# Gated linear attention: moving masked copies, relus and a normalisation from VectorE to ScalarE, gates into PSUM, and x by a transfer within SBUF

## The chip, the core and the metric

The kernel runs on one core of a Trainium2 chip. The core has engines that run side by side, each with its own queue of instructions: TensorE (PE: matmuls, and PEld: its weight loads), VectorE (DVE), ScalarE (ACT), GpSimd (POOL) and SyncE (SP), which only issues transfers here. They wait for each other through semaphores. The metric is the device time of one execution in microseconds, the median of several runs.

## The reference

The whole program is a decoder of two layers: attention, cross attention and experts, each followed by a residual and a normalisation, over 32 blocks of 128 tokens with 256 features. The change lies in the first attention of the first layer only, a gated linear attention with 16 heads of 16 features:

```python
q = (x @ Wq.T).reshape(b, s, N_HEADS, D_HEAD)      # k and v likewise
q = elu(q * SCALE) + 1.0
k = elu(k) + 1.0
gate = sigmoid(x @ Wg.T + bg)
def step(S, inp):
    S = g_t[:, :, None, None] * S + k_t[..., :, None] * v_t[..., None, :]
    y_t = einsum('bhi,bhij->bhj', q_t, S)
...
x = layernorm(x + y @ Wo.T)
```

Each of the 32 blocks is a sequence of its own. The layer norm has no weights: it subtracts the mean and multiplies by one over the root of the variance plus 1e-5.

## The kernel before

**Tiling.** The work goes by pairs of blocks, 16 pairs (p = 0 to 15) of 256 tokens; a pair is 128 partitions x 512 values in most tiles. Every float32 matrix is split into a float16 high part and a float16 low part, and each product is made of three matmuls (`product`, L215). So most results are read twice: ScalarE makes the high copy, VectorE or GpSimd the low part.

**Four halves.** The attention of a pair is done in four parts, called half 0 to 3 in the code (two groups of 8 heads for each of 2 blocks). For each, TensorE spreads the gates (`spread_gates`, tile GB) and makes the scores (`scores`, tile S); VectorE turns the gates into products of gates with a scan (tile decay, L578) and multiplies them onto the scores (tile att, L584); ScalarE makes att's high part (`att_hi`, L472) and GpSimd its low part (`att_lo`, L409); TensorE multiplies by v (`values`, tile O).

**Features of the next pair.** In the step of pair p the features of pair p + 1 are made. proj_q fills PSUM tile MQ, ScalarE takes exp, VectorE a relu (L538), and `min(exp, 1) + relu` gives qfeat (L542), which is elu + 1. Its high part is q_hi (L545), and q_heads_hi are four copies of that in which all but one quarter of the heads are zero (`mask_heads`, L282: a multiplication with a column of 0 and 1). GpSimd makes the low part and its four masked copies. k goes the same way without masks (MK, L551, L554). Gates: proj_g, ScalarE's tanh (L467), then four small operations on VectorE (`gates`), of which the last, gate_parts (L570), packs high and low part.

**Tail of earlier pairs.** Pair p - 1's output is transposed (`transpose_ctx`, tile MT), multiplied by Wo (`output`, MT), and added to x (`residual`, L138); bn_stats gives mean and variance, GpSimd the inverse root (`tail_rstd`, tiles vare and rstd). Pair p - 2 is normalised on VectorE (`tail_apply`, tile xn, L165), copied by ScalarE into the kept x (`tail_copy_x`, L177), transposed by TensorE (`tail_transpose`, L184), and its transpose cut into xT_hi by ScalarE (L191) and xT_lo by VectorE (L196).

**Order.** Every engine's order is written out by hand in its own `step`, and each runs its list in order: an instruction that waits holds all behind it. `over_pairs_deep` calls the steps: pairs 0 and 1, a loop over pairs 2 to 13, pairs 14 and 15. `more` says that a next pair exists, `before` how many earlier pairs have a tail. On VectorE the middle of the list reads

```python
half(p, 1)
feature_q(p + 1, 1 - u)
tail_xT_low(dve, mem, tl, p - 2, MT[:])
feature_k(p + 1, 1 - u)
half(p, 2)
```

MQ, MK, MT, GB and S exist once each, so proj_v waits until q's features are made, proj_g until k's are, and a scan's end frees GB for the next.

Of the kernel before, what the change touches and what calls it, by code (L numbers as in the profile page):

```python
# [8 lines left out]
ALU = mybir.AluOpType  # L9
# [3 lines left out]
P = 128  # L13
D = 256
# [96 lines left out]
class Tail:  # L111
# [4 lines left out]
    def __init__(self, sem, sb):  # L116
        self.r = sb("r", [P, 2, D])
        self.stats = sb("stats", [P, 2, 6])
        self.moments = sb("moments", [P, 2, 2])
        self.vare = sb("vare", [P, 2])  # L120
        self.rstd = sb("rstd", [P, 2])
        self.xn = sb("xn", [P, 2, D])
        self.y_done = sem("y_done")
        self.r_done = sem("r_done")
        self.moments_done = sem("moments_done")
        self.vare_done = sem("vare_done")
        self.rstd_done = sem("rstd_done")
        self.xn_done = sem("xn_done")
        self.x_stored = sem("x_stored")
        self.xT_done = sem("xT_done")  # L130
        self.xT_high = sem("xT_high")
        self.xT_low = sem("xT_low")
# [17 lines left out]
def tail_rstd(pool, mem, tl, p):  # L150

    after(pool, tl.moments_done, 2 * p + 2)
    pool.tensor_tensor(tl.vare[:], tl.moments[:, :, 1], mem.eps, ALU.add)\
        .then_inc(tl.vare_done, 1)
    after(pool, tl.vare_done, p + 1)
    pool.tensor_tensor(tl.rstd[:], tl.vare[:], mem.neg_half, ALU.pow).then_inc(tl.rstd_done, 1)


def tail_apply(dve, tl, p, r, xn_used):
# [145 lines left out]
def gated_attention(nc, mem, spare_rows, x, xT0, wq, wk, wv, wo, wg, bg, diagonals_in, head_rows_in):  # L305


    with ExitStack() as ctx:
# [13 lines left out]
        q_heads = [parts(sb, f"q_heads{u}", [P, HG, DB, PT]) for u in range(2)]  # L322
        k_T = [parts(sb, f"kT{u}", [P, DB, PT]) for u in range(2)]
        v_cut = [parts(sb, f"v{u}", [P, 2, D]) for u in range(2)]
        gtanh, gate = sb("gtanh", [GROWS, 2, P]), sb("gate", [GROWS, 2, P])
        gate_hi = sb("gate_hi", [GROWS, 2, P], F16)
        gate_parts = [sb(f"gate_parts{u}", [GROWS, 2, P], F16) for u in range(2)]
        decay = [sb(f"decay{n}", [P, HH, P]) for n in range(2)]
# [10 lines left out]
        MQ = ps("MQ", [P, 2, PT])  # L339
        MK = ps("MK", [P, 2, PT])  # L340
        MT = ps("MT", [P, 2, PT])

        consts_loaded = sem("consts_loaded")
        xt_loaded = [sem(f"xt_loaded{u}") for u in range(2)]
# [18 lines left out]
        @block.sync  # L363
        def _(sp):
            def load_xt(p, k, u):
                after(sp, x_low, p - 1)
                sp.dma_start(xt[u][:], xT0[:, :, pair_tokens(p)]).then_inc(xt_loaded[u], 16)

            def step(p, k, u, before, more):
                after(sp, tl.r_done, p - 1)  # L370
                sp.dma_start(xb[u][:], x[:, pair_tiles(p), :]).then_inc(xb_loaded[u], 16)
                if more >= 2:
                    load_xt(p + 2, k + 1, u)

            load_xt(0, 0, 0)
            w.load(sp, WQ, wq)
            w.load(sp, WK, wk)
            sp.dma_start(b_g[:], bg).then_inc(consts_loaded, 16)
            mem.load_constants(sp, consts_loaded)
            w.load(sp, WV, wv)  # L380
            w.load(sp, WG, wg)
            sp.dma_start(head_rows[:], head_rows_in).then_inc(consts_loaded, 16)
            sp.dma_start(diagonals[:], diagonals_in).then_inc(consts_loaded, 16)
            load_xt(1, 0, 1)
            w.load(sp, WO, wo)
            over_pairs_deep(sp, step)
            sp.wait_ge(zero_stored, 16 * len(spare_rows))

        @block.gpsimd
        def _(pool):  # L390
# [21 lines left out]
            def step(p, k, u, before, more):  # L412
                att_lo(p, 0)
                if more:
                    q_lo(p + 1, 1 - u)
                att_lo(p, 1)
                if more:
                    k_lo(p + 1, 1 - u)
                att_lo(p, 2)
                if more:  # L420
                    split_q(p + 1, 1 - u)
                if more >= 2:
                    x_lo(p + 2, u)
                if before:
                    tail_rstd(pool, mem, tl, p - 1)
                att_lo(p, 3)

            w.low(pool, WQ)
# [8 lines left out]
            w.low(pool, WO)  # L437
            x_lo(1, 1)
            over_pairs_deep(pool, step)
            tail_rstd(pool, mem, tl, NP - 1)  # L440

        @block.scalar
        def _(act):
# [5 lines left out]
            def exp_q(p):  # L449
                after(act, q_done, p + 1)  # L450
                act.activation(qexp[:], MQ[:], ACT.Exp, scale=HEAD_SCALE).then_inc(qexp_done, 1)

            def exp_k(p):
                after(act, k_done, p + 1)
                act.activation(kexp[:], MK[:], ACT.Exp).then_inc(kexp_done, 1)

            def k_hi(p, u):
                after(act, kfeat_done, p + 1)
# [23 lines left out]
            def step(p, k, u, before, more):  # L482
                att_hi(p, 0)
                if before:
                    copy_o(p - 1, 1)
                if more:
                    exp_q(p + 1)
                if before >= 2:
                    tail_copy_x(act, mem, tl, p - 2)
                att_hi(p, 1)  # L490
                if more:
                    exp_k(p + 1)
                if before >= 2:
                    tail_xT_high(act, mem, tl, p - 2, MT[:])
                if before:
                    ctxT_hi(p - 1)
                if more:
                    k_hi(p + 1, 1 - u)
                    tanh_g(p + 1)
                copy_o(p, 0)  # L500
                att_hi(p, 2)
                if more:
                    v_hi(p + 1, 1 - u)
                att_hi(p, 3)
                if more >= 2:
                    x_hi(p + 2, k + 1, u)
# [5 lines left out]

            w.high(act, WV)
            exp_k(0)
            k_hi(0, 0)
            w.high(act, WG)
            act.wait_ge(half_bg_done, 1)
# [6 lines left out]
                act.dma_start(rows, zero_rows[:, 0:rows.shape[1]]).then_inc(zero_stored, 16)  # L524
            over_pairs_deep(act, step)
            copy_o(NP - 1, 1)
            tail_copy_x(act, mem, tl, NP - 2)
            tail_xT_high(act, mem, tl, NP - 2, MT[:])
            ctxT_hi(NP - 1)
            tail_copy_x(act, mem, tl, NP - 1)  # L530
            tail_xT_high(act, mem, tl, NP - 1, MT[:])

        @block.vector
        def _(dve):

            def feature_q(p, u):
                after(dve, qexp_done, p + 1)
                dve.tensor_scalar(qrelu[:], MQ[:], HEAD_SCALE, 0.0, ALU.mult, ALU.max)\  # L538
                    .then_inc(qrelu_done, 1)
                after(dve, qrelu_done, p + 1)  # L540
                after(dve, heads_low, p)
                dve.scalar_tensor_tensor(qfeat[:], qexp[:], 1.0, qrelu[:], ALU.min, ALU.add)\  # L542
                    .then_inc(qfeat_done, 1)
                after(dve, qfeat_done, p + 1)
                dve.tensor_copy(q_cut.hi[:], qfeat[:]).then_inc(q_high, 1)  # L545
                after(dve, q_high, p + 1)
                mask_heads(dve, mem.half_mask, q_heads[u].hi, q_cut.hi, heads_high)

            def feature_k(p, u):
                after(dve, kexp_done, p + 1)  # L550
                dve.tensor_scalar(krelu[:], MK[:], 0.0, None, ALU.max).then_inc(krelu_done, 1)  # L551
                after(dve, krelu_done, p + 1)
                after(dve, k_low, p)
                dve.scalar_tensor_tensor(kfeat[:], kexp[:], 1.0, krelu[:], ALU.min, ALU.add)\  # L554
                    .then_inc(kfeat_done, 1)
# [5 lines left out]
            def gates(p, u):  # L561

                after(dve, gtanh_done, p + 1)
                dve.tensor_scalar(gate[:], gtanh[:], 0.5, 0.5, ALU.mult, ALU.add).then_inc(gate_done, 1)
                after(dve, gate_done, p + 1)
                dve.memset(gate[:, :, 0:1], 0.0).then_inc(gate0_done, 1)
                after(dve, gate0_done, p + 1)
# [21 lines left out]

            def residual(p, k, u):  # L590
                dve.wait_ge(xb_loaded[u], 16 * (k + 1))
                tail_residual(dve, tl, p, MT[:], xb[u][:])
                tail_stats(dve, tl, p, tl.r)

            def step(p, k, u, before, more):
                half(p, 0)
                if before >= 2:
                    tail_apply(dve, tl, p - 2, tl.r, tl.x_stored)
                half(p, 1)
                if more:  # L600
                    feature_q(p + 1, 1 - u)
# [20 lines left out]
            gates(0, 0)  # L622
            v_lo(0, 0)
            over_pairs_deep(dve, step)
            tail_apply(dve, tl, NP - 2, tl.r, tl.x_stored)
            tail_xT_low(dve, mem, tl, NP - 2, MT[:])
            ctxT_lo(NP - 1)
            residual(NP - 1, NP // 2 - 1, 1)
            tail_apply(dve, tl, NP - 1, tl.r, tl.x_stored)
            tail_xT_low(dve, mem, tl, NP - 1, MT[:])  # L630

        @block.tensor
        def _(pe):
# [4 lines left out]
                project_T(pe, MQ, w.cut[WQ], blocks_of(xc[u])).then_inc(q_done, 1)  # L638

            def proj_k(p, u):  # L640
                after(pe, gtanh_done, p)
                project_T(pe, MK, w.cut[WK], blocks_of(xc[u])).then_inc(k_done, 1)

            def proj_v(p, u):
# [20 lines left out]
            def scores(p, n, u):  # L665
                h = 4 * p + n
                blk, tok = n % 2, slice((n // 2) * P, (n // 2 + 1) * P)
                after(pe, heads_high, p + 1)
                after(pe, heads_low, p + 1)
                after(pe, k_low, p + 1)  # L670
                after(pe, att_done, h)
                scores_by_half(pe, S, k_T[u], q_heads[u], blk, tok).then_inc(s_done, 1)
# [1717 lines left out]
```

## Time and profile before

| | us |
|---|---|
| median of 3 runs | 2850.75 |
| lowest and highest | 2847.87, 2858.95 |
| the profiled execution | 2849.2 |
| its span, first to last instruction | 2847.4 |
| busy in the span: PE, PEld, DVE, ACT, POOL | 2052.5, 1652.6, 1840.6, 1129.9, 1298.8 |
| mean granted TensorE clock | 0.834 of full speed |

The busy times are averages over stages with different limits; the gated attention is one of them, about a sixth of the span. In a row of the timeline stand the start, the time taken, the engine, the line, the operation, out<-in with shapes, the count of instructions that the row joins, and in brackets the engine's idle time before it with the instruction that ended it. Consecutive rows of one engine can overlap by some 0.1 us. Matmuls are pipelined, so the times of single matmuls add up to more than they take.

### The profile page before, as it was taken

To read this page: it belongs to the slowest core of one execution; us is meant where nothing else is said; L and a number is where in the kernel's file an instruction comes from. 1 tells how busy PE (TensorE), PEld (TensorE's weight loads), DVE (VectorE), ACT (ScalarE), POOL (GpSimd) and SP (SyncE) were. 2 spreads that over 40 slices of the span, in tenths; PEclk is the share of its full clock that TensorE was granted. 3 is DMA by queue.
4 is the path that set the end of the run, shared out by engine and by line. 5 is a ranking of instruction groups with operands and counts; after the bars stand their busy time and mean duration, and the time that the engine had idled before them with its cause. 6 is when DMAs were issued, how large, how long until landed. Compare 5 with 4: busy or idle time off the path is not lost. (4 is left out here: it accounts for less than half of the span.)

```text
span 2847.4 us, 60714 instructions
## 1 busy us (share of the span) xinstructions
PE 2052.5 (72%) x21300; PEld 1652.6 (58%) x21301; DVE 1840.6 (65%) x3208; ACT 1129.9 (40%) x1880; POOL 1298.8 (46%) x1140
## 2 busy tenths in 40 slices
PE   5666666487877127999999999947757788711585
PEld 3444444365655016999999999936635666511474
DVE  6999998478886794434444434356647888756554
ACT  2333323255554213444444444434425555420343
POOL 4555454345443643545454545432124554450464
PEclk7677677689997558999999999968979999855798
DMA  2000000100000642333232323230010000051120
GB/s 65 16 22 15 15 22 8 34 13 11 14 8 1 207 149 39 49 50 48 49 49 49 50 48 50 43 72 12 0 33 13 12 11 11 1 177 61 54 70 26
DMA packets 94501, 119.35 MB, mean 42 GB/s; under 512 B 10620, under 2 KB 82943, under 8 KB 94400
## 3 DMA queue, kind: packets, MB, share of 16 engines
q0 software_dynamic: 31680, 48.25, 9.6%
q1 hardware_dynamic: 53920, 60.55, 6.8%
q10 hardware_dynamic: 8800, 9.18, 1.0%
q8 instruction: 66, 1.08, 0.2%
q14 instruction: 35, 0.29, 0.0%
HBM read 77.56 MB, written 42.21 MB: 42 GB/s over the span
## 5 line engine op out<-in xcount | busy, mean ns | idle before, releaser
L1673 POOL DMA_INDIRECT x_kept<-L_y,L_token x142 | 251.1, 1769 | 353.7 <-DVE L_gate L1788 234.5
L1782 DVE TENSOR_TENSOR L_hT_lo<-L_h,L_hT_hi 128x512 f16<-128x512 f32 x330 | 228.6, 693 | 227.1 <-ACT L_hT_hi L1748 227.1
L219 PE MATMUL L_YB<-L_down_hi,L_hT_hi 128*128 x1320 | 360.7, 273 | 15.3 <-DVE L_r L1807 14.1
L219 PE MATMUL L_HB<-L_xT_hi,L_up_hi 128*128 128x256 f16 x1320 | 361.6, 274 | 11.4 <-DVE L_xT_lo L1776 11.4
L220 PE MATMUL L_HB<-L_xT_lo,L_up_hi 128*128 128x256 f16 x1320 | 361.4, 274 | 0.0
L221 PE MATMUL L_HB<-L_xT_hi,L_up_lo 128*128 128x256 f16 x1320 | 361.2, 274 | 0.0
L220 PE MATMUL L_YB<-L_down_lo,L_hT_hi 128*128 x1320 | 360.5, 273 | 0.0
L221 PE MATMUL L_YB<-L_down_hi,L_hT_lo 128*128 x1320 | 360.5, 273 | 0.0
L1643 POOL DMA_INDIRECT L_rows<-gated_rows,L_token x188 | 188.1, 1001 | 189.5 <-SPq L1581 133.0
L1738 ACT ACTIVATE L_xT_hi<-L_XB 128x512 f16<-128x512 f32 x94 | 56.4, 600 | 471.9 <-PE L_XB L1692 323.2
L1747 ACT ACTIVATE L_h<-L_HB 128x512 f32<-128x512 f32 x330 | 196.5, 596 | 99.3 <-PE L_HB L221 90.0
L1827 DVE TENSOR_SCALAR L_y<-L_YB,L_gate 128x256 f32<-128x256 f32 x142 | 62.2, 480 | 250.7 <-PE L_YB L221 244.9
L1748 ACT ACTIVATE L_hT_hi<-L_HB 128x512 f16<-128x512 f32 x330 | 195.1, 591 | 0.0
L409 POOL TENSOR_TENSOR ga_attc_lo<-ga_att,ga_attc_hi 128x1024 f16<-128x1024 f32 x64 | 136.7, 2136 | 71.4 <-ACT ga_attc_hi L472 71.4
L219 PEld LDWEIGHTS L_YB<-L_down_hi,L_hT_hi 128*128 128x128 f16 x1320 | 129.4, 98 | 36.2 <-issue 21.2
L578 DVE TENSOR_TENSOR_SCAN ga_decay<-ga_GB,ga_diagonals 128x1024 f32<-128x1024 f32 x64 | 146.2, 2285 | 6.4 <-PE ga_GB L661 2.4
L219 PEld LDWEIGHTS L_HB<-L_xT_hi,L_up_hi 128*128 x1320 | 129.6, 98 | 30.8 <-issue 16.1
L221 PEld LDWEIGHTS L_HB<-L_xT_hi,L_up_lo 128*128 x1320 | 129.7, 98 | 15.6
L220 PEld LDWEIGHTS L_HB<-L_xT_lo,L_up_hi 128*128 x1320 | 129.7, 98 | 15.2
L220 PEld LDWEIGHTS L_YB<-L_down_lo,L_hT_hi 128*128 128x128 f16 x1320 | 129.3, 98 | 15.2 <-issue 0.2
L221 PEld LDWEIGHTS L_YB<-L_down_hi,L_hT_lo 128*128 128x128 f16 x1320 | 129.4, 98 | 14.9
L949 DVE TENSOR_REDUCE L0x_neg_max<-L0x_A 128x4 f16<-128x512 f32 x128 | 87.9, 686 | 48.3 <-PE L0x_A L1049 46.6
(450 smaller groups left out, 6405.7 us busy)
## 6 DMA issues: line engine op xcount, KB each, us to landing
gated_rows<-L_x ACTq DMA_DIRECT2D x2, 4224.0 KB, 17.0
x_kept<-L_x SPq DMA_DIRECT2D x2, 4096.0 KB, 14.6
r_raw<-in_L_ffn_up_w SPq DMA_DIRECT2D x16, 512.0 KB, 4.2
r_raw<-in_L_ffn_down_w SPq DMA_DIRECT2D x16, 512.0 KB, 4.4
r_raw<-in_L_ffn_W SPq DMA_DIRECT2D x16, 512.0 KB, 4.0
ga_xt<-in_xT SPq DMA_DIRECT2D x16, 256.0 KB, 2.9
ga_xb<-in_x SPq DMA_DIRECT2D x16, 256.0 KB, 2.8
L0x_ct<-in_ctxT SPq DMA_DIRECT2D x16, 256.0 KB, 2.7
```

Of the source, the lines that this page charges most:

```text
L219: pe.matmul(out, s_hi, m_hi, start=start, stop=False)
L220: pe.matmul(out, s_hi, m_lo, start=False, stop=False)
L221: return pe.matmul(out, s_lo, m_hi, start=False, stop=stop)
L409: pool.tensor_tensor(att_cut[n % 2].lo[:], att[n % 2][:], att_cut[n % 2].hi[:], ALU.subtract)\
L578: dve.tensor_tensor_scan(decay[n % 2][:].rearrange("p h t -> p (h t)"), GB[:].rearrange("p h t -> p (h t)"), diagonals[:].rearrange("p h t ...
L949: dve.tensor_reduce(neg_max[n % 2][:, 4 * a:4 * a + 4], A[:], AX.X, ALU.max, negate=True)\
L1643: pool.indirect_dma_start(rows[u][:, t, :], None, gated_rows, token(s, t)).then_inc(rows_loaded[u], 16)
L1673: pool.indirect_dma_start(x_rows, token(s, t), y[s % RING][:, t, :], None, compute_op=ALU.add).then_inc(added, 16)
L1747: act.activation(h32[g % 2][:], bank[:], gelu)
L1748: act.activation(hT[u % 2].hi[:, 2 * g:2 * g + 2, :], bank[:], gelu).then_inc(h_high, 1)
L1782: dve.tensor_tensor(hT[u % 2].lo[:, 2 * g:2 * g + 2, :], h32[g % 2][:], high, ALU.subtract)\
L1827: done = dve.tensor_scalar(y[u][:, t, :], YB[:, t, 0:D], gate[u][:, t, :], None, ALU.mult)
```

## The change

ScalarE gets, in the gated attention: the relus of q and k, straight from PSUM behind their exps; q_hi; the four masked copies of it (two behind exp_k of the next pair, two behind tanh); and the normalisation, as one activation for each block that multiplies by rstd and adds a shift. GpSimd computes the shift, minus mean times rstd (`tail_shift` for `tail_rstd`). The float32 gates lie in the unused half of PSUM tile MK instead of SBUF, so proj_k of the next pair waits for gate_parts. The copy of xn into the kept x is no longer ScalarE's: SyncE issues a transfer within SBUF.

```diff
+def tail_shift(pool, mem, tl, p):
+    after(pool, tl.moments_done, 2 * p + 2)
+    pool.tensor_tensor(tl.minus_mean[:], mem.zeros32[:, 0:2], tl.moments[:, :, 0], ALU.subtract)
+    tail_rstd(pool, mem, tl, p)
+    after(pool, tl.rstd_done, p + 1)
+    pool.tensor_tensor(tl.shift[:], tl.minus_mean[:], tl.rstd[:], ALU.mult).then_inc(tl.shift_done, 1)
+
+def tail_apply_act(act, tl, p):
+    after(act, tl.shift_done, p + 1)
+    after(act, tl.x_stored, 16 * p)
+    after(act, tl.xT_done, p)
+    for j in range(2):
+        act.activation(tl.xn[:, j, :], tl.r[:, j, :], ACT.Identity, bias=tl.shift[:, j:j + 1],
+                       scale=tl.rstd[:, j:j + 1]).then_inc(tl.xn_done, 1)
+
+def tail_send_x(sp, mem, tl, p):
+    after(sp, tl.xn_done, 2 * p + 2)
+    sp.dma_start(mem.x[:, pair_tiles(p), 0:D], tl.xn[:]).then_inc(tl.x_stored, 16)
...
-        gtanh, gate = sb("gtanh", [GROWS, 2, P]), sb("gate", [GROWS, 2, P])
+        gtanh = sb("gtanh", [GROWS, 2, P])
...
+        gate = MK[0:GROWS, 1, :].rearrange("g (j t) -> g j t", j=2)
...   SyncE, step(p)
                     load_xt(p + 2, k + 1, u)
+                if before >= 2:
+                    tail_send_x(sp, mem, tl, p - 2)
...   SyncE, after the steps
+            tail_send_x(sp, mem, tl, NP - 2)
+            tail_send_x(sp, mem, tl, NP - 1)
+            sp.wait_ge(tl.x_stored, 16 * NP)
...   GpSimd, step(p), and the same after the steps for NP - 1
-                    tail_rstd(pool, mem, tl, p - 1)
+                    tail_shift(pool, mem, tl, p - 1)
...   ScalarE
             def exp_q(p):
                 after(act, q_done, p + 1)
                 act.activation(qexp[:], MQ[:], ACT.Exp, scale=HEAD_SCALE).then_inc(qexp_done, 1)
+                act.activation(qrelu[:], MQ[:], ACT.Relu, scale=HEAD_SCALE).then_inc(qrelu_done, 1)
             def exp_k(p):
                 after(act, k_done, p + 1)
                 act.activation(kexp[:], MK[:], ACT.Exp).then_inc(kexp_done, 1)
+                act.activation(krelu[:], MK[:], ACT.Relu).then_inc(krelu_done, 1)
+            def q_hi(p):
+                after(act, qfeat_done, p + 1)
+                act.activation(q_cut.hi[:], qfeat[:], ACT.Copy).then_inc(q_high, 1)
+            def split_q(p, u, heads):
+                after(act, q_high, p + 1)
+                for h in heads:
+                    act.activation(q_heads[u].hi[:, h, :, :], q_cut.hi[:], ACT.Copy,
+                                   scale=mem.half_mask[:, h:h + 1]).then_inc(heads_high, 1)
...   ScalarE, step(p)
                 if more:
                     exp_q(p + 1)
                 if before >= 2:
-                    tail_copy_x(act, mem, tl, p - 2)
+                    tail_apply_act(act, tl, p - 2)
                 att_hi(p, 1)
                 if more:
                     exp_k(p + 1)
+                if more:
+                    q_hi(p + 1)
+                    split_q(p + 1, 1 - u, (0, 1))
                 if before >= 2:
                     tail_xT_high(act, mem, tl, p - 2, MT[:])
...
                     tanh_g(p + 1)
+                    split_q(p + 1, 1 - u, (2, 3))
                 copy_o(p, 0)
                 att_hi(p, 2)
...   ScalarE, before and after the steps
             exp_k(0)
+            q_hi(0)
+            split_q(0, 0, range(HG))
             k_hi(0, 0)
...
-            tail_copy_x(act, mem, tl, NP - 2)
+            tail_apply_act(act, tl, NP - 2)
...
-            tail_copy_x(act, mem, tl, NP - 1)
+            tail_apply_act(act, tl, NP - 1)
...   VectorE, feature_q, feature_k, gates, residual, step
-                dve.tensor_scalar(qrelu[:], MQ[:], HEAD_SCALE, 0.0, ALU.mult, ALU.max)\
-                    .then_inc(qrelu_done, 1)
...
+                after(dve, heads_high, HG * p)
                 dve.scalar_tensor_tensor(qfeat[:], qexp[:], 1.0, qrelu[:], ALU.min, ALU.add)\
                     .then_inc(qfeat_done, 1)
-                after(dve, qfeat_done, p + 1)
-                dve.tensor_copy(q_cut.hi[:], qfeat[:]).then_inc(q_high, 1)
-                after(dve, q_high, p + 1)
-                mask_heads(dve, mem.half_mask, q_heads[u].hi, q_cut.hi, heads_high)
...
-                dve.tensor_scalar(krelu[:], MK[:], 0.0, None, ALU.max).then_inc(krelu_done, 1)
...
-                dve.tensor_scalar(gate[:], gtanh[:], 0.5, 0.5, ALU.mult, ALU.add).then_inc(gate_done, 1)
+                dve.tensor_scalar(gate, gtanh[:], 0.5, 0.5, ALU.mult, ALU.add).then_inc(gate_done, 1)
...
                 dve.wait_ge(xb_loaded[u], 16 * (k + 1))
+                after(dve, tl.xn_done, 2 * p)
                 tail_residual(dve, tl, p, MT[:], xb[u][:])
...
                 half(p, 0)
-                if before >= 2:
-                    tail_apply(dve, tl, p - 2, tl.r, tl.x_stored)
                 half(p, 1)
...   TensorE
             def proj_k(p, u):
-                after(pe, gtanh_done, p)
+                after(pe, g_ready, p)
...
-                after(pe, heads_high, p + 1)
+                after(pe, heads_high, HG * (p + 1))
```

## Rows read from the trace of the kernel before

**Rows 1.** Busy time by stretch: time, PE, PEld, DVE, ACT, POOL, clock, DMA.

```profile
200.00:300.00 100.00, 67.91 (x697) 46.40 (x698) 90.13 (x98) 30.61 (x48) 50.84 (x44) 0.71 0.05 16
```

**Rows 2.** Timeline of VectorE, one step from 178.88 to 209.63.

```profile
178.88 2.29 DVE L578 TENSOR_TENSOR_SCAN ga_decay<-ga_GB,ga_diagonals 128x1024 f32<-128x1024 f32 x1
...
182.35 0.73 DVE L165 TENSOR_SCALAR ga_xn<-ga_r,ga_moments,ga_rstd 128x256 f32<-128x256 f32 x2
...
186.95 0.68 DVE L538 TENSOR_SCALAR ga_qrelu<-ga_MQ 128x512 f32<-128x512 f32 x1
...
188.39 0.43 DVE L545 CAST ga_q_hi<-ga_qfeat 128x512 f16<-128x512 f32 x1
188.85 4.00 DVE L282 TENSOR_SCALAR ga_q_heads_hi<-ga_q_hi,const 128x512 f16<-128x512 f16 x4
192.77 0.68 DVE L196 TENSOR_TENSOR L_xT_lo<-ga_MT,L_xT_hi 128x512 f32 x1
...
194.08 0.69 DVE L554 SCALAR_TENSOR_TENSOR ga_kfeat<-ga_kexp,ga_krelu 128x512 f32<-128x512 f32 x1
194.69 2.28 DVE L578 TENSOR_TENSOR_SCAN ga_decay<-ga_GB,ga_diagonals 128x1024 f32<-128x1024 f32 x1
...
199.50 2.30 DVE L570 SCALAR_TENSOR_TENSOR ga_gate_parts<-ga_gate_hi,const,ga_gate 64x256 f16<-64x256 f16 x1
...
207.31 0.69 DVE L138 TENSOR_TENSOR ga_r<-ga_MT,ga_xb 128x512 f32<-128x512 f32 x1 [0.86 <-PE ga_MT L221]
...
209.63 2.29 DVE L578 TENSOR_TENSOR_SCAN ga_decay<-ga_GB,ga_diagonals 128x1024 f32<-128x1024 f32 x1 [0.43 <-issue]
```

**Rows 3.** Lines L570 and L282 on VectorE: shortest, median, longest in ns.

```profile
L570 DVE SCALAR_TENSOR_TENSOR ga_gate_parts<-ga_gate_hi,const,ga_gate x16: 479/2296/2300, 26.2 to 476.5; 64x256 f16<-64x256 f16 x16
...
L282 DVE TENSOR_SCALAR ga_q_heads_hi<-ga_q_hi,const x64: 339/346/2204, 18.8 to 469.5; 128x512 f16<-128x512 f16 x64
```

**Rows 4.** Timeline of GpSimd, the same step.

```profile
178.98 0.20 POOL L153 TENSOR_TENSOR ga_vare<-ga_moments,const 128x2 f32<-128x2 f32 x1 [0.27 <-DVE ga_moments L147]
...
190.01 2.17 POOL L409 TENSOR_TENSOR ga_attc_lo<-ga_att,ga_attc_hi 128x1024 f16<-128x1024 f32 x1
...
199.40 2.12 POOL L409 TENSOR_TENSOR ga_attc_lo<-ga_att,ga_attc_hi 128x1024 f16<-128x1024 f32 x1 [2.33 <-ACT ga_attc_hi L472]
```

**Rows 5.** Timeline of ScalarE, the same step.

```profile
184.62 0.59 ACT L451 ACTIVATE ga_qexp<-ga_MQ 128x512 f32<-128x512 f32 x1
...
189.09 0.60 ACT L455 ACTIVATE ga_kexp<-ga_MK 128x512 f32<-128x512 f32 x1 [0.97 <-PE ga_MK L221]
189.59 0.59 ACT L191 ACTIVATE L_xT_hi<-ga_MT 128x512 f32 x1
...
196.77 0.47 ACT L467 ACTIVATE ga_gtanh<-ga_MK,ga_half_bg 64x256 f32<-64x256 f32 x1 [0.93 <-PE ga_MK L221]
197.14 0.36 ACT L476 ACTIVATE ga_ctxn<-ga_O 128x256 f32<-128x256 f32 x1
198.27 1.06 ACT L472 ACTIVATE ga_attc_hi<-ga_att 128x1024 f16<-128x1024 f32 x1 [0.76 <-DVE ga_att L584]
```

**Rows 6.** Timeline of TensorE, the same step.

```profile
185.63 0.88 PE L184 MATMUL ga_MT<-const,ga_xn 128*128 128x128 f32 x4
...
188.78 0.27 PE L221 MATMUL ga_MK<-ga_xc_hi,ga_w_lo 128*128 128x256 f16 x1
...
193.60 1.09 PE L693 MATMUL ga_MT<-const,ga_ctxn 128*128 128x128 f32 x4 [3.79 <-DVE L_xT_lo L196]
...
202.53 0.42 PE L220 MATMUL ga_MQ<-ga_w_lo,ga_xc_hi 128*128 128x256 f16 x1
```

**Rows 7.** Timeline of ScalarE in other stages: activations with column operands.

```profile
538.31 0.84 ACT L884 ACTIVATE L0x_q_hi<-L0x_MP,L0x_bq 128x256 f16<-128x256 f32 x2 [2.83 <-PE L0x_MP L221]
...
2677.73 1.09 ACT L1753 ACTIVATE L_y<-L_r,L_shift,L_rstd 128x256 f32<-128x256 f32 x2 [2.75 <-DVE L_shift L1820]
```

**Rows 8.** Transfers by issuing line: count, KB, median us to landing.

```profile
ga_xb<-in_x SPq DMA_DIRECT2D x16, 256.0 KB, 2.8
```

More of the change, by code:

```diff
@@ L128, in __init__ @@
         self.xn_done = sem("xn_done")
+        self.minus_mean, self.shift, self.shift_done = sb("minus_mean", [P, 2]), sb("shift", [P, 2]), sem("shift_done")
         self.x_stored = sem("x_stored")
@@ L439, in _ @@
             over_pairs_deep(pool, step)
-            tail_rstd(pool, mem, tl, NP - 1)
+            tail_shift(pool, mem, tl, NP - 1)
         @block.scalar
@@ L624, in _ @@
             over_pairs_deep(dve, step)
-            tail_apply(dve, tl, NP - 2, tl.r, tl.x_stored)
             tail_xT_low(dve, mem, tl, NP - 2, MT[:])
@@ L628, in _ @@
             residual(NP - 1, NP // 2 - 1, 1)
-            tail_apply(dve, tl, NP - 1, tl.r, tl.x_stored)
             tail_xT_low(dve, mem, tl, NP - 1, MT[:])
```

## The prediction

> **What bounds the kernel now.** I first asked each engine's busy time in stretches of the span. The gated attention is the first stage of the program, and in its middle VectorE is busy 90% of the time, TensorE 68%, GpSimd 51%, ScalarE 31% [rows 1]. That says where the work is, not which wait ends last, so I laid one pair's timeline out, engine by engine: the step that starts with the scan of half 0 at 178.88 and ends with that of the next pair at 209.63, 30.75 us later [rows 2]. I count from 178.88 below and call that moment 0.
>
> VectorE runs almost without a gap from 0 to 22 or so. Its long pieces there are the four masks (4.00) and, further on, gate_parts (2.30) [rows 2]. Neither is long by itself: one mask has taken 0.339 at the shortest and 2.204 at the longest, gate_parts 0.479 at the shortest and 2.296 in the median [rows 3]. In the pair the masks span GpSimd's att_lo of half 1 (190.01, 2.17), and gate_parts starts 0.1 behind att_lo of half 2 (199.40, 2.12) and ends only after it [rows 2, 4]. So, by the shortest times, 2.6 and 1.8 us of these rows are waits on GpSimd, 4.4 a pair.
>
> The reader is to see a second thing: in the back half VectorE is not what ends the step. The residual waits 0.86 for TensorE's output matmuls [rows 2]. These stand behind proj_v, which stands behind values of half 2, which need att_lo of half 2, which needs ScalarE's att_hi of half 2 at 19.39 (198.27) [rows 4, 5]. So the period is set by two pieces: from 0 to the start of that att_hi, and from there a chain ScalarE, GpSimd, TensorE, residual, moments that takes 11.36 us more and in which VectorE's scan and gates have slack. ScalarE itself was idle 0.76 before that att_hi [rows 5], waiting for VectorE's att, three links behind scan 2.
>
> **The change, part by part.** From VectorE go xn (0.73), the q relu (0.68), the k relu (about the same), q_hi (0.43) and the masks (4.00): 6.5 us. gate_parts should fall from 2.30 to about 0.48, its unblocked time, 1.8 us more [rows 2, 3]. Together 8.3 of 30.75.
>
> What matters is what VectorE then waits for. After qfeat its next piece is xT_lo, which needs ScalarE's xT_hi; then kfeat; then scan 2. Before, ScalarE issued xT_hi directly behind exp_k (189.09, then 189.59) and it lay finished while VectorE was still masking [rows 2, 5]. Now the k relu, q_hi and two masks stand between them on ScalarE. And exp_k cannot move forward: it needs proj_k, which stands behind values of half 0 and behind the transposes of xn on TensorE.
>
> So I add up the new chain. exp_q starts at 5.74 as now. The q relu starts one activation later; two 128x512 ones follow each other at 0.50 (189.09 to 189.59), so at 6.2, and the normalisation at 6.7 [rows 5]. The trace has exactly this normalisation elsewhere, two activations 128x256 with two column operands: 1.09 [rows 7]. xn is ready at 7.8. The transposes started at 6.75 (185.63) [rows 6]; now 7.85, 1.1 later. All that TensorE has behind them shifts by as much, and exp_k goes from 10.21 to 11.3.
>
> Behind exp_k: k relu at 11.8, q_hi at 12.3, done at about 12.95 (the masks read it, so they wait for its end). A mask on ScalarE is not in the trace. From below it is a plain 128x512 activation, 0.50 from start to start. From above I add one column operand: the normalisation's half, 0.545, against 0.36 for a plain copy of 256 columns (197.14) is 0.18 for two, so 0.1 for one [rows 5, 7]. I take 0.60, since the mask has that operand. Two masks put xT_hi at 14.2, its end at 14.8, and xT_lo at 14.85. It was at 13.89 (192.77) [rows 2]. So VectorE, with 5.8 us less to do by then, reaches xT_lo 0.95 later than before.
>
> From xT_lo the chain goes on as now: the context transposes (193.60), values of half 1, proj_g, tanh (196.77), all 0.95 later [rows 5, 6]. Values of half 1 also need att_lo of half 1, which GpSimd has queued behind q_lo, and q_lo now waits for ScalarE's q_hi: 12.95 plus 1.1 (half of att_lo's 2.17 for half the elements) plus 2.17 is 16.2; the context transposes end at 16.8, so it just fits [rows 4, 6]. Behind tanh come the other two masks, 1.2, then copy_o, then att_hi of half 2. Of this ScalarE's idle 0.76 absorbs a part: 0.95 + 1.20 - 0.76 = 1.4 us later. The rest of the step, 11.36, is unchanged, since VectorE's faster gates only lengthen its wait for the output matmuls. Each step that has all parts (pairs 2 to 14, 13 of them) therefore grows by 1.4: **18 us**.
>
> Bounds of this term: with masks at 0.50 (four, 0.4 less) and the normalisation at 0.84, what two activations with one column operand took [rows 7], it is 0.75 a pair, 10 us. From above, TensorE now idles about 1 us ahead of proj_k; should its 12 matmuls run at 0.42 each, as proj_v's do, and not at 0.27, that is at most 1.8 more [rows 6], 3.2 a pair or 42 us.
>
> The rest. Pairs 0 and 1 have no x part, only masks between tanh and att_hi: about 0.5 each, 1 us. The last pair has no q or k; losing xn from VectorE gives back 0.3. The end is serial: the normalisation of pair 14 now stands on the path behind copy_o (1.1), that of pair 15 costs 1.09 instead of 0.73 (0.4), GpSimd's minus_mean and shift add two small operations each time (0.20 by vare's row [rows 4], with their waits about 0.5, twice 1.0), and SyncE waits for the last x transfer. No transfer within SBUF is in the trace; one of the same 256 KB from HBM took 2.8 [rows 8]. It runs beside the transposes, xT_hi and xT_lo (0.88, 0.59, 0.68 [rows 2, 5, 6]), so 0.7 stays. That makes 3.2. Inside the loop I cost the transfer at nothing: it has a whole step before the next normalisation asks for it, and SyncE's next load waits for a residual that comes later still. If it took over 30 us, it would stall ScalarE. minus_mean and shift cost nothing in the loop either: they delay att_lo of half 3 by 0.5 in GpSimd's queue, and TensorE asks for that only after proj_q. The prologue keeps its time: more on ScalarE, less on VectorE.
>
> Sum: 18 + 1 - 0.3 + 3.2 = 22 us. The profiled execution took 2849.2 around its span of 2847.4; the median of the runs is 2850.75, 1.6 above it. I predict **2871**.
>
> One rule speaks against the change. ScalarE takes 0.5 to 0.6 for a mask, VectorE 0.339 when free and up to 2.204 when not [rows 3]. The Trainium skill ("ScalarE: Activation LUTs", Rules for kernel authors) tells to keep relu and multiplications on VectorE. By that rule four masks cost 1.4 where they were and 2.4 where they go, 1.0 worse a pair; by the row of this pair, 4.00, they are 1.6 better off. For the masks' own time the trace contradicts it, for their place in ScalarE's queue my sum agrees with it.
>
> **The rivals.** *VectorE was the bound, and what it loses comes off.* For it speaks its 90%. If half of the 8.3 came through, 13 x 4.15 = 54 us: 2795. The waits on GpSimd that would vanish are real. The Trainium skill ("SBUF — State Buffer", SBUF: two separate sides) describes one port pair that VectorE and GpSimd lock in turn, whole instructions long; by it gates in PSUM leave the lock, and the rows of 0.479 and 2.296 agree. It decides only if xT_hi is done by the time VectorE has finished qfeat (about 7.9); ScalarE's order forbids it, since exp_k alone starts at 10.2. 8%.
>
> *TensorE at the higher of its clock levels in the back half* (the mean granted is 0.71 [rows 1]). proj_v at 0.27 and not 0.42 gives back up to 1.8 a pair: 13 x (1.4 - 1.8) + 4 is about 0: 2848. Nothing makes TensorE denser there. 10%, a fifth of it below -0.5%.
>
> *The new queue is cheaper than I price it*: the low bounds, 10 + 4 = 14 us, 2863; still less if exp_k hides some of it. 20%.
>
> *proj_k falls to the lower clock*: 42 + 4 us, 2895. 12%.
>
> **How the numbers follow.** My case has 50%, its own range 2864 to 2880. A measurement here tells about 0.5%, 14 us, from nothing; my 22 are just beyond. Slower: my case and the last rival, 62%. Same: the cheap queue and most of the clock case, 28%. Faster: the first rival and the rest of the clock case, 10%. The range leaves out the first rival and the far ends: 2844 to 2895.
>
> **What would show it.** In the changed profile: VectorE idle for about 6 us ahead of xT_lo, released by ScalarE's xT_hi; gate_parts near 0.5; ScalarE near 14 us busy a pair (9.4 now, by its 30.61 in 100, and 4.6 more); exp_k at about 11.3 and att_hi of half 2 at 20.8 in a step; period about 32. I am wrong if xT_lo comes earlier than 13.9, or if the step shrinks behind att_hi, by TensorE's clock or by GpSimd running faster once VectorE leaves it alone.

## The result, and the profile after

The changed kernel takes **2876.93 us** (median of 6 runs, 2871.24 to 2885.91); the kernel before 2850.34 beside it. The ratio is 1.0093, with a 95% interval of 1.0071 to 1.0115: 26.6 us slower. 2871 was predicted, with a range of 2844 to 2895.

The profiled execution took 2885.91, the slowest of the six, so its rows lie 9 us above the median. Busy time in the same stretch of it as [rows 1], with the same columns:

```profile
200.00:300.00 100.00, 69.41 (x641) 45.53 (x639) 60.21 (x65) 40.11 (x67) 46.89 (x45) 0.65 0.07 24
```

VectorE is busy 60% where it was 90%, ScalarE 40% where it was 31%, TensorE about as before, and the clock column stands at 0.65 where it was 0.71. An engine lost a third of its work and the stage became longer.

Two rows of VectorE's timeline give the mean step: the scans that begin pair 2 and pair 15, first of the changed kernel, then of the kernel before.

```profile
89.16 2.29 DVE L621 TENSOR_TENSOR_SCAN ga_decay<-ga_GB,ga_diagonals 128x1024 f32<-128x1024 f32 x1
...
522.72 2.26 DVE L621 TENSOR_TENSOR_SCAN ga_decay<-ga_GB,ga_diagonals 128x1024 f32<-128x1024 f32 x1
```

```profile
86.63 2.29 DVE L578 TENSOR_TENSOR_SCAN ga_decay<-ga_GB,ga_diagonals 128x1024 f32<-128x1024 f32 x1
...
485.69 2.26 DVE L578 TENSOR_TENSOR_SCAN ga_decay<-ga_GB,ga_diagonals 128x1024 f32<-128x1024 f32 x1
```

13 steps take 433.56 against 399.06: 33.35 and 30.70 a step, 34.5 us in all. The two pairs ahead of them take 2.5 more (89.16 against 86.63). Up to the first transfer of the next stage the profiled execution is 39.7 longer (566.47 against 526.80), so nearly the whole loss lies in these steps. Behind that transfer, where the code is the same, it is 3.0 shorter; there the profiled executions of the kernels in this document took between 2310.9 and 2323.6, so a few us between two of them need not come from an edit.

Now one step, from 190.28 (call it 0 again) to 225.47, as [rows 2, 4, 5, 6] show one of before. It is the longest of the 13 (35.19), so it shows the loss larger than the mean step has it. VectorE:

```profile
190.28 2.29 DVE L621 TENSOR_TENSOR_SCAN ga_decay<-ga_GB,ga_diagonals 128x1024 f32<-128x1024 f32 x1
...
208.40 0.69 DVE L221 TENSOR_TENSOR L_xT_lo<-ga_MT,L_xT_hi 128x512 f32 x1 [8.11 <-ACT L_xT_hi L216]
209.01 1.25 DVE L597 SCALAR_TENSOR_TENSOR ga_kfeat<-ga_kexp,ga_krelu 128x512 f32<-128x512 f32 x1
210.19 2.28 DVE L621 TENSOR_TENSOR_SCAN ga_decay<-ga_GB,ga_diagonals 128x1024 f32<-128x1024 f32 x1
...
215.26 0.47 DVE L613 SCALAR_TENSOR_TENSOR ga_gate_parts<-ga_gate_hi,const,ga_MK 64x256 f16<-64x256 f16 x1
...
225.47 2.29 DVE L621 TENSOR_TENSOR_SCAN ga_decay<-ga_GB,ga_diagonals 128x1024 f32<-128x1024 f32 x1 [0.30 <-issue]
```

ScalarE, the same step:

```profile
197.27 0.59 ACT L482 ACTIVATE ga_qexp<-ga_MQ 128x512 f32<-128x512 f32 x1
197.75 0.60 ACT L483 ACTIVATE ga_qrelu<-ga_MQ 128x512 f32<-128x512 f32 x1
198.23 1.10 ACT L174 ACTIVATE ga_xn<-ga_r,ga_shift,ga_rstd 128x256 f32<-128x256 f32 x2
...
204.80 0.60 ACT L487 ACTIVATE ga_kexp<-ga_MK 128x512 f32<-128x512 f32 x1 [4.02 <-PE ga_MK L246]
...
206.43 1.33 ACT L497 ACTIVATE ga_q_heads_hi<-ga_q_hi,const 128x512 f16<-128x512 f16 x2
207.67 0.57 ACT L216 ACTIVATE L_xT_hi<-ga_MT 128x512 f32 x1
...
212.41 0.47 ACT L510 ACTIVATE ga_gtanh<-ga_MK,ga_half_bg 64x256 f32<-64x256 f32 x1 [0.93 <-PE ga_MK L246]
212.78 1.32 ACT L497 ACTIVATE ga_q_heads_hi<-ga_q_hi,const 128x512 f16<-128x512 f16 x2
214.00 0.36 ACT L519 ACTIVATE ga_ctxn<-ga_O 128x256 f32<-128x256 f32 x1
214.27 1.05 ACT L515 ACTIVATE ga_attc_hi<-ga_att 128x1024 f16<-128x1024 f32 x1
```

TensorE (the transposes of xn and one of proj_k's 12 matmuls), then GpSimd:

```profile
199.38 1.12 PE L209 MATMUL ga_MT<-const,ga_xn 128*128 128x128 f32 x4 [1.03 <-ACT ga_xn L174]
...
202.42 0.42 PE L246 MATMUL ga_MK<-ga_xc_hi,ga_w_lo 128*128 128x256 f16 x1
```

```profile
206.48 1.16 POOL L428 TENSOR_TENSOR ga_q_lo<-ga_qfeat,ga_q_hi 128x512 f16<-128x512 f32 x1 [9.36 <-ACT ga_q_hi L492]
207.59 2.13 POOL L440 TENSOR_TENSOR ga_attc_lo<-ga_att,ga_attc_hi 128x1024 f16<-128x1024 f32 x1
```

The reader is to see four things. VectorE stands idle for 8.11 us ahead of xT_lo, and ScalarE's xT_hi releases it. ScalarE itself is idle for 4.02 ahead of exp_k, waiting for proj_k. TensorE waits 1.03 for the normalisation before it can transpose, and a matmul of proj_k then takes 0.42, not the 0.27 of [rows 6]: in this step it runs at the lower of TensorE's two clock levels (1.2 GHz), where it ran at the higher (2.4 GHz). And at the end of the row of ScalarE, copy_o and att_hi follow each other without the 0.76 of idle time that stood there [rows 5].

The transfer within SBUF, 256 KB, lands after 2.5 (count, KB, median us to landing), and nothing in the loop waits for it:

```profile
L_x<-ga_xn SPq DMA_DIRECT2D x16, 256.0 KB, 2.5
```

### The profile page after: what moved, and what is told of

Its sections match the earlier page's. It is cut to its first block and busy times, and to the rows that moved or that the text cites. A ratio compares the mean times of both kernels' runs of the same rounds, so it can differ in the third digit from the quotient of the medians.

```text
span 2884.1 us, 60800 instructions
## 1 busy us (share of the span) xinstructions
PE 2083.7 (72%) x21300; PEld 1663.9 (58%) x21301; DVE 1720.8 (60%) x3064; ACT 1199.9 (42%) x2008; POOL 1307.1 (45%) x1172
## 5 line engine op out<-in xcount | busy, mean ns | idle before, releaser
L940 ACT ACTIVATE L0x_prob<-L0x_S 128x1024 f32<-128x1024 f32 x64 | 65.5, 1024 | 128.9 <-PE L0x_S L1104 128.8
```

The source lines that it names most:

```text
L940: act.activation(prob[n % 2][:], S[n % 2][:], ACT.Exp, scale=HEAD_SCALE).then_inc(exp_done, 1)
```

## The experiments

Every ratio below is against the kernel before, timed beside it, with its 95% interval.

**Only the gates.** The kernel before, with the gates in PSUM:

```diff
-        gtanh, gate = sb("gtanh", [GROWS, 2, P]), sb("gate", [GROWS, 2, P])
+        gate = MK[0:GROWS, 1, :].rearrange("g (j t) -> g j t", j=2)
...
-                after(pe, gtanh_done, p)
+                after(pe, g_ready, p)
```

> The kernel before with only the gates moved into PSUM. My theory (the step is set by ScalarE's queue up to att_hi of half 2 and by the chain behind it; VectorE has slack at its gates): gate_parts falls from 2.30 to about 0.47, the residual's wait for the output matmuls grows by as much, and the time stays: 2850, within 5. Rival, VectorE is the bound: 1.8 us in each of 15 steps, 27 less, 2823.

Measured: 2849.78 against 2850.73, 0.9996 (0.998 to 1.0011). From its timeline of VectorE, gate_parts, v_lo and the residual of one step:

```profile
201.78 0.47 DVE L571 SCALAR_TENSOR_TENSOR ga_gate_parts<-ga_gate_hi,const,ga_MK 64x256 f16<-64x256 f16 x1
...
207.77 0.69 DVE L560 TENSOR_TENSOR ga_v_lo<-ga_MQ,ga_v_hi 128x512 f16<-128x512 f32 x1 [1.85 <-ACT ga_v_hi L464]
209.34 0.69 DVE L138 TENSOR_TENSOR ga_r<-ga_MT,ga_xb 128x512 f32<-128x512 f32 x1 [0.88 <-PE ga_MT L221]
```

gate_parts is down from 2.30 to 0.47, but v_lo now waits 1.85 for ScalarE, where it waited 0.29 before, and the residual still waits 0.88 for TensorE. So it is v_lo's wait that grew, not the residual's as expected. 1.8 us a step were saved on the busiest engine and nothing came off. VectorE was not the bound in the back half.

**The normalisation back on VectorE.** The changed kernel, with this part undone (x still goes by transfer):

```diff
 VectorE   half(p, 0)
+          if before >= 2: the two tensor_scalar of tail_apply
 ScalarE   exp_q(p + 1)
-          tail_apply_act(act, tl, p - 2)
 GpSimd
-          tail_shift(pool, mem, tl, p - 1)
+          tail_rstd(pool, mem, tl, p - 1)
```

> The changed kernel with the normalisation back on VectorE (GpSimd's minus_mean and shift go with it; x still by transfer). My theory: the transposes of xn start 1.1 earlier in each step of pairs 2 to 14 and the end loses about 2: 13 x 1.1 + 2 = 16 less than 2877, so 2861, and exp_k starts at 10.2 to 11.5 in a step. Rival, the loss is the lower clock of TensorE and not the queue: the clock in the stage stays near 0.65 and the time within 5 of 2877. Rival, the masks alone are the loss: 2877 less the end's 2, 2875.

Measured: 2845.72 against 2850.73, 0.9984 (0.9968 to 1.0), so 31 less than the changed kernel where 16 were expected. ScalarE in one step, which starts at 179.13:

```profile
188.95 0.60 ACT L496 ACTIVATE ga_kexp<-ga_MK 128x512 f32<-128x512 f32 x1 [1.07 <-PE ga_MK L255]
...
191.82 0.57 ACT L225 ACTIVATE L_xT_hi<-ga_MT 128x512 f32 x1
...
198.22 1.05 ACT L524 ACTIVATE ga_attc_hi<-ga_att 128x1024 f16<-128x1024 f32 x1
```

exp_k is at 9.8, xT_hi at 12.7, att_hi of half 2 at 19.1, where before it was at 19.4: with all the masks in ScalarE's queue the step is as long as it was (30.74 on average over the 13 steps, 30.70 before). The loss hung on the normalisation, and on more of it than its 1.1 us: proj_k is back at the higher clock in all 13 steps, as in the kernel before. One third of its matmuls (busy us, mean ns):

```profile
L255 PE MATMUL ga_MK<-ga_xc_hi,ga_w_lo 128*128 128x256 f16 x52 | 14.2, 273 | 0.0
```

**The masks late.** The changed kernel with ScalarE's order changed:

```diff
                     q_hi(p + 1)
-                    split_q(p + 1, 1 - u, (0, 1))
...
-                    split_q(p + 1, 1 - u, (2, 3))
                 copy_o(p, 0)
                 att_hi(p, 2)
+                    split_q(p + 1, 1 - u, range(HG))
                     v_hi(p + 1, 1 - u)
```

> The changed kernel with ScalarE's four masks moved behind att_hi of half 2, where it waits some 5.8 us for proj_v; the work is the same, only the order differs. My theory (place in the queue): xT_hi starts 1.25 earlier behind exp_k and nothing stands between tanh and copy_o. If kfeat then runs beside att_lo of half 1, att_hi of half 2 comes 1.4 a step earlier: 2859; if it has to wait for att_lo's end, as the first qfeat did, 0.5 a step: 2870. Rival, ScalarE's amount of work or TensorE's clock is the loss: 2877, unchanged.

Measured: 2865.64 against 2850.73, 1.0052 (1.0035 to 1.0069): 11 less than the changed kernel, between the two forms of my theory. kfeat on VectorE and what GpSimd does meanwhile:

```profile
200.03 2.61 DVE L596 SCALAR_TENSOR_TENSOR ga_kfeat<-ga_kexp,ga_krelu 128x512 f32<-128x512 f32 x1
```

```profile
199.97 2.12 POOL L440 TENSOR_TENSOR ga_attc_lo<-ga_att,ga_attc_hi 128x1024 f16<-128x1024 f32 x1
```

kfeat takes 2.61, not 0.69 [rows 2], and ends 0.55 after att_lo of half 1. What the earlier xT_hi won, kfeat lost to that wait. About half of what came off lies ahead of exp_k, where the edit changes nothing (exp_k at 12.57 on average over the 13 steps, 13.06 in the changed kernel): fewer of proj_k's matmuls ran at the lower clock (339 ns on average in 12 steps, 383 in the changed kernel).

**Early order.** The changed kernel with q_hi and xT_hi ahead of exp_k as well:

```diff
                 att_hi(p, 1)
+                    q_hi(p + 1)
+                    tail_xT_high(act, mem, tl, p - 2, MT[:])
                     exp_k(p + 1)
-                    q_hi(p + 1)
-                    split_q(p + 1, 1 - u, (0, 1))
-                    tail_xT_high(act, mem, tl, p - 2, MT[:])
                     ctxT_hi(p - 1)
...             and the masks behind att_hi(p, 2), as in the run before
```

> The changed kernel with ScalarE's order alone changed: q_hi and xT_hi ahead of exp_k, the four masks behind att_hi of half 2. My theory: xT_lo at about 10.0 in a step, kfeat behind att_lo of half 1 at 12.7, scan 2 at 13.2 and att_hi of half 2 at 16.8 against 19.4 in the kernel before: 2.6 less a step in 13 steps, the end's 3 more: 2820, at the outside 2812 to 2835. Rival, TensorE's clock: the step stays above 30.7 since the clock goes on falling: 2850 or more. Rival, the other chain (TensorE from values of half 0 to proj_g) is as long: 2845.

Measured: 2819.74 against 2850.73, 0.9897 (0.9867 to 0.9927). The time is the one expected, the way to it only in part: att_hi of half 2 comes at 18.27 on average over the 13 steps (19.70 before), not at 16.8, so in the profiled execution these steps give 21.8 and not the 34 that were reckoned. Pairs 0 and 1 give 4.0 that were not, and 5.2 lie behind the stage, where the code is the same. ScalarE in the step that starts at 198.87:

```profile
208.28 0.61 ACT L492 ACTIVATE ga_q_hi<-ga_qfeat 128x512 f16<-128x512 f32 x1
208.80 0.58 ACT L216 ACTIVATE L_xT_hi<-ga_MT 128x512 f32 x1
211.88 0.60 ACT L487 ACTIVATE ga_kexp<-ga_MK 128x512 f32<-128x512 f32 x1 [2.50 <-PE ga_MK L246]
...
217.23 1.06 ACT L515 ACTIVATE ga_attc_hi<-ga_att 128x1024 f16<-128x1024 f32 x1 [1.68 <-DVE ga_att L626]
218.20 2.54 ACT L497 ACTIVATE ga_q_heads_hi<-ga_q_hi,const 128x512 f16<-128x512 f16 x4
```

The same instructions, but xT_hi is at 9.9, att_hi of half 2 at 18.4, and the four masks fill idle time ahead of v_hi. From exp_k to att_hi of half 2 it takes 5.57 on average, 9.28 in the changed kernel: the place in the queue, not the amount of work, decides here. The normalisation and its wait stay in this run, and exp_k still comes late (12.70 on average).

**The transposes later.** The changed kernel with one move in TensorE's order:

```diff
                 scores(p, 1, u)
-                if before >= 2: tail_transpose(pe, mem, tl, p - 2, MT)
                 values(p, 0, u)
                 spread_gates(p, 2, u)
                 if more: proj_k(p + 1, 1 - u)
+                if before >= 2: tail_transpose(pe, mem, tl, p - 2, MT)
                 scores(p, 2, u)
```

> The changed kernel with one line of TensorE's order changed: the transposes of xn stand behind proj_k, not ahead of values of half 0. All of ScalarE's new work stays. My theory now (the normalisation's delay reaches the step by TensorE's queue, doubled by a lower clock in proj_k): exp_k starts at 9.8 to 10.3 in most steps, the step is 30.5, and only the end's 2.6 are left of the loss: 2848 to 2855. Rival, ScalarE's longer queue is itself the loss: above 2865.

Measured: 2847.85 against 2850.14, 0.9998 (0.9988 to 1.0008): 29 less than the changed kernel. ScalarE, in the step that starts at 211.51:

```profile
218.52 1.10 ACT L174 ACTIVATE ga_xn<-ga_r,ga_shift,ga_rstd 128x256 f32<-128x256 f32 x2
...
221.31 0.60 ACT L487 ACTIVATE ga_kexp<-ga_MK 128x512 f32<-128x512 f32 x1 [0.29 <-PE ga_MK L246]
```

The normalisation is on ScalarE and as late as ever, but exp_k is at 9.8, since proj_k no longer stands behind the wait for it. (In every other step exp_k is at 11.4.) The 13 steps take 399.2, as in the kernel before, with all of ScalarE's new work in them.

**Filling the gap.** The changed kernel with useless work for TensorE while it waits; the results are overwritten:

```diff
                 if before >= 2:
+                    after(pe, tl.r_done, p - 1)
+                    for n in range(8):
+                        pe.matmul(MT[:, n % 2, :], w.cut[WO].hi[:, 0, 0:P], w.cut[WO].hi[:, 1, :], ...)
                     tail_transpose(pe, mem, tl, p - 2, MT)
```

> The changed kernel with 8 needless matmuls of 256 columns into MT ahead of the transposes of xn, where TensorE waits 1.0 to 1.7 us for ScalarE; they are overwritten and add work, no result. If the clock in proj_k falls because TensorE idles there: proj_k takes 1.5 in nearly all steps where it took up to 2.75, and the time is 13 x 1.2 = 15 less than 2877, 2862. If the lower clock has nothing to do with that gap: 2877 or some microseconds more.

Measured: 2856.0 against 2850.14, 1.0016 (1.0002 to 1.003): 21 less than the changed kernel, with more work. One third of proj_k's matmuls between 86 and 480 (busy us, mean ns), first of the changed kernel, 12 steps of which lie there, then of this one, with all 13:

```profile
L246 PE MATMUL ga_MK<-ga_xc_hi,ga_w_lo 128*128 128x256 f16 x48 | 18.4, 383 | 0.0
```

```profile
L246 PE MATMUL ga_MK<-ga_xc_hi,ga_w_lo 128*128 128x256 f16 x52 | 14.2, 273 | 0.0
```

And the filling, the transposes and one matmul of proj_k in a step, then the stretch of [rows 1] again:

```profile
186.72 1.05 PE L753 MATMUL ga_MT<-ga_w_hi 128*128 128x256 f16 x8
187.83 0.66 PE L209 MATMUL ga_MT<-const,ga_xn 128*128 128x128 f32 x4
...
189.79 0.27 PE L246 MATMUL ga_MK<-ga_xc_hi,ga_w_lo 128*128 128x256 f16 x1
```

```profile
200.00:300.00 100.00, 67.89 (x714) 45.41 (x715) 67.14 (x74) 43.42 (x72) 52.17 (x50) 0.76 0.07 24
```

383 ns fall to 273 and the clock column rises from 0.65 to 0.76. Nothing else was touched: the transposes still need the same normalisation and ScalarE has the same queue. So proj_k runs at the lower clock in most steps where TensorE stands still ahead of it, and in none where that time is filled (here) or gone (the normalisation back on VectorE). Not all of the 21 is loss paid back: one third of the output matmuls, in the back half, fell to 309 ns, from 384 in the changed kernel and 374 in the one before.

**Only the tail.** The kernel before with the normalisation on ScalarE, the shift on GpSimd and x by transfer; masks, relus and gates stay:

```diff
 VectorE
-          tail_apply(dve, tl, p - 2, tl.r, tl.x_stored)
 ScalarE
-          tail_copy_x(act, mem, tl, p - 2)
+          tail_apply_act(act, tl, p - 2)
 GpSimd
-          tail_rstd(pool, mem, tl, p - 1)
+          tail_shift(pool, mem, tl, p - 1)
 SyncE
+          tail_send_x(sp, mem, tl, p - 2)
```

> The kernel before with only the tail's part of the change: normalisation on ScalarE, shift on GpSimd, x by transfer within SBUF. My theory: exp_k comes 0.65 later, or 1.9 where proj_k falls to the lower clock, but VectorE's masks last until 13.4 in a step and hide both; only the end's 2.6 show: 2853, within 5. Rival, the normalisation costs its delay wherever it stands: 13 x 0.65 + 3 = 11 or more, 2862 and up.

Measured: 2841.78 against 2850.14, 0.9975 (0.996 to 0.9991): 8 less, where I had expected 3 more. The hidden part held: in a step that starts at 146.18 the masks run until 161.5, and exp_k at 158.04 is long done. What I had left out is that scan 1 starts 0.65 earlier without xn on VectorE (at 3.47 in a step, 4.11 before), and in steps with an early proj_q that comes off. It is not shown that all 8 come from the edit: in the profiled execution the next stage begins 2.0 earlier than before (524.84 against 526.80), and 9.7 more come off behind it, where the code is the same.

```profile
149.65 2.28 DVE L608 TENSOR_TENSOR_SCAN ga_decay<-ga_GB,ga_diagonals 128x1024 f32<-128x1024 f32 x1
...
157.50 4.00 DVE L307 TENSOR_SCALAR ga_q_heads_hi<-ga_q_hi,const 128x512 f16<-128x512 f16 x4
161.42 0.68 DVE L221 TENSOR_TENSOR L_xT_lo<-ga_MT,L_xT_hi 128x512 f32 x1
```

```profile
158.04 0.60 ACT L485 ACTIVATE ga_kexp<-ga_MK 128x512 f32<-128x512 f32 x1 [1.36 <-PE ga_MK L246]
```

So the same normalisation that costs 31 in company of the other parts costs nothing alone. The two moves collide: by these rows, the masks on VectorE had covered the wait that the normalisation brings.

**Early order, normalisation on VectorE.** The early order with the normalisation undone as above.

> The reordered kernel (q_hi and xT_hi ahead of exp_k, masks behind att_hi of half 2) with the normalisation back on VectorE. My theory: exp_k at 10.2 instead of 12.3 to 13.3 in a step; kfeat then waits for GpSimd's att_lo of half 1, so scan 2 starts at 13.5 and att_hi of half 2 at 17.1 instead of 18.0 to 18.6: 1.2 less a step and 2.6 less at the end than 2820: 2802, at the outside 2795 to 2812. Rival, GpSimd's queue from q_lo to att_lo of half 1 already sets it: 2817.

Measured: 2807.37 against 2850.14, 0.9843 (0.9826 to 0.986): 12 less than the early order, inside the outer bounds. What holds the step now is kfeat, 2.32 long, beside att_lo of half 1:

```profile
206.75 2.32 DVE L603 SCALAR_TENSOR_TENSOR ga_kfeat<-ga_kexp,ga_krelu 128x512 f32<-128x512 f32 x1 [0.21 <-ACT ga_krelu L497]
```

```profile
206.40 2.12 POOL L449 TENSOR_TENSOR ga_attc_lo<-ga_att,ga_attc_hi 128x1024 f16<-128x1024 f32 x1
```

**att_lo of half 1 first.** The kernel of the last run with GpSimd's order changed:

```diff
                 att_lo(p, 0)
+                att_lo(p, 1)
                 if more:
                     q_lo(p + 1, 1 - u)
-                att_lo(p, 1)
```

> The kernel of the run before (q_hi and xT_hi early, masks late, normalisation on VectorE) with GpSimd's att_lo of half 1 ahead of q_lo. My theory (kfeat, with two inputs in SBUF, waits for the GpSimd instruction that runs when it is issued): att_lo of half 1 then runs from 9.2 to 11.4 in a step and is over when kfeat is issued at 11.6; only q_lo (1.15) is left to wait for, or nothing, so scan 2 starts 0.7 to 1.4 earlier than 13.8: 9 to 18 less than 2807, 2789 to 2798. Rival, kfeat takes 2.3 for another reason: no change, 2807.

Measured: 2794.48 against 2850.04, 0.9798 (0.9781 to 0.9814). Of the versions run, this is the fastest.

```profile
175.83 1.63 DVE L603 SCALAR_TENSOR_TENSOR ga_kfeat<-ga_kexp,ga_krelu 128x512 f32<-128x512 f32 x1 [0.39 <-ACT ga_krelu L497]
...
204.53 0.69 DVE L603 SCALAR_TENSOR_TENSOR ga_kfeat<-ga_kexp,ga_krelu 128x512 f32<-128x512 f32 x1 [0.21 <-ACT ga_krelu L497]
```

```profile
175.75 1.17 POOL L437 TENSOR_TENSOR ga_q_lo<-ga_qfeat,ga_q_hi 128x512 f16<-128x512 f32 x1
...
202.55 2.13 POOL L449 TENSOR_TENSOR ga_attc_lo<-ga_att,ga_attc_hi 128x1024 f16<-128x1024 f32 x1 [3.52 <-ACT ga_attc_hi L524]
204.63 1.61 POOL L437 TENSOR_TENSOR ga_q_lo<-ga_qfeat,ga_q_hi 128x512 f16<-128x512 f32 x1
```

kfeat no longer waits for att_lo. What is left is between kfeat and q_lo, and whichever starts first holds up the other: in 7 of the 13 steps q_lo does, 1.17 long, and kfeat takes 1.63; in the other 6 kfeat does, 0.69 long, and q_lo takes 1.61. Both were in the expectation.

## Why the prediction came out as it did, step by step

*VectorE is not the bound; freeing it gains nothing.* Held. The gates alone moved the time by nothing, and in the changed kernel VectorE waits for ScalarE's xT_hi, 8.1 us where I had written about 6.

*gate_parts falls to about 0.48.* Held: 0.47. A second VectorE instruction waited for GpSimd too: kfeat took 2.61, 2.32 and 1.25 when GpSimd's att_lo ran, and ended some 0.55 after it each time; it took 0.69 in the step of the last run that is shown, where att_lo was ending as it began. The Trainium skill ("SBUF — State Buffer", SBUF: two separate sides) says that a VectorE instruction with two inputs in SBUF and a GpSimd instruction that reads SBUF take a shared pair of ports in turn, each for the whole instruction. These rows agree with that. I had costed kfeat as not waiting. In the changed kernel that did not decide the step; in the reordered ones it did.

*The chain up to the transposes.* Held in its sizes: the relu follows exp_q by 0.48, the normalisation takes 1.10, the transposes wait 1.03 for it.

*"All that TensorE has behind them shifts by as much, and exp_k goes from 10.21 to 11.3."* This step failed. exp_k came at 12.3 to 14.5 in the 13 steps. Here are their means, in us, worked out from the timelines of one profiled execution each: the kernel before, the changed one, and the changed one with the gap filled.

| | before | changed | gap filled |
|---|---|---|---|
| step's start to exp_q | 6.09 | 6.52 | 6.24 |
| exp_q to exp_k | 4.34 | 6.54 | 5.35 |
| exp_k to att_hi of half 2 | 9.27 | 9.28 | 9.11 |
| from there to the step's end | 10.99 | 11.01 | 10.32 |
| the whole step | 30.70 | 33.35 | 31.03 |

All that a step lost lies ahead of exp_k, 2.6 and not 1.1. Between exp_q and exp_k 1.0 is left with the gap filled, and that is the normalisation, as forecast. The other 1.2 is the lower clock: the step took TensorE's matmuls to run as before, and in 10 of the 13 steps all or some of proj_k's did not. I had this as a rival, at 12% and for all steps or none; it was what happens in most steps, and it comes out of my own step, since the wait that I had put ahead of proj_k is what brings it. The last 0.4 lies ahead of exp_q, which I had taken as unmoved; proj_q's matmuls ran slower too (one third of them 384 ns on average, 353 before), but no run tests that part.

*The masks in the queue, 0.95 + 1.20 - 0.76 = 1.4 a step.* Of this 1.1 is the normalisation again, and 0.3 was left for the masks and what else is new behind exp_k. On average none of that showed: from exp_k to att_hi of half 2 the table has 9.28 against 9.27, though two masks take 1.33 (1.2 was reckoned) and the idle 0.76 is used up. With all four masks in the queue and the normalisation back on VectorE the step was as long as before. So the 11 us that moving them took off show what a better place gains, not what they had cost.

*The rest of the step, 11.36, is unchanged.* Held: 10.99 and 11.01 on average.

*The ends.* 2.9 were reckoned (3.2 - 0.3). Not measured by a run of its own; in the two traces the stretch from the scan that begins pair 15 to the next stage's first transfer is 2.6 longer. Pairs 0 and 1 were to cost 1 and cost 2.5.

*The sum.* 22 was predicted, 26.6 measured, and that they are so near is partly luck. In the profiled execution the 13 steps lost 34.5 and not 18: the normalisation and the masks cost 1.0 a step and not 1.4, and the clock, left out, cost more than that. That execution lost 36.7 in all, with more of the lower clock than the others by its clock of 0.824 (0.825 to 0.830 in the five others). There is a slip in the sum as well: the 22 were added to the profiled execution's 2849.2; from the median, 2850.75, it is 2873.

*The rival that VectorE was the bound* fell with the first run. *That ScalarE's queue is cheaper than priced* holds for the masks, as above, and was outweighed by the clock.

What stays open: why the lower clock comes in some steps and not in others of the same kernel. In 3 of the 13 steps of the changed kernel proj_k ran at the higher one behind the same wait. In the run with the transposes moved, the steps alternate between the two.

## What to carry to other kernels

Work taken off the busiest engine is worth what the engine then waits for: follow the queue of the engine that takes the work, up to the first thing that someone else needs. An instruction that is new at a place where nothing waits can hold back, in order, what everybody waits for; putting the four masks into ScalarE's idle time, and xT_hi ahead of exp_k, turned the same work from 27 us lost into 31 us won. And when a change makes TensorE stand still for a microsecond, look at the duration of its next matmuls before counting only the microsecond.

## What the runs showed of the hardware

More work made the kernel faster: 8 needless matmuls a step in a gap of 1.0 to 1.7 us, and proj_k's matmuls went from 383 ns on average (12 steps) to 273, the granted clock of the stretch from 0.65 to 0.76, the time from 2876.9 to 2856.0. The wait between VectorE and GpSimd goes both ways: kfeat took up to 1.9 us longer beside att_lo, and in the last kernel q_lo took 0.46 longer beside kfeat.
